# Group scores: two members' scaled weights in one TensorE load

## What was changed

For quads 0 to 123 the weights of two of the first six members lie next to each other, (0, 1), (2, 3) and (4, 5), and one load brings both as 64 columns; the matmul passes the members that either of the two needs. Each column tile is now 64 wide, so two groups of a quad run beside each other, and the other two lie to their right in columns ("halves"). This makes 272 member columns on 128 partitions where there were 267. Five columns of a group are surplus (four of a member with itself, one of a pair that is there already); GpSimd sets them to -30000 after the fetch. The gates come in pieces of 216, 216 and 136 columns. Sums and gates each go to two tensors in HBM. The last four quads keep the loads of 32 columns.

```diff
+    TWOS = tuple((a, a + 1 if a else 0) for a in range(0, XH, 2))
+    HALF_MEMBER = sum(G - m0 for _, m0 in TWOS)
+    BY_MEMBER = 2 * HALF_MEMBER
+    PIECE = -(-RINGED // QB)
...
                 def make_member_scores(quad):
                     block, at = divmod(quad, BLOCK)
                     col = 0
+                    if quad < QUADS - STEP:
+                        for a, m0 in TWOS:
+                            for half in range(2):
+                                for c in range(CH):
+                                    for odd in range(2):
+                                        t, g = 2 * half + odd, QB * at + 2 * half + odd
+                                        row = a * BG + 2 * g
+                                        two = scaled_w[:, block % 2, c, row:row + 2, :].rearrange("p x h -> p (x h)")
+                                        last = nc.tensor.matmul(
+                                            by_member[2 * CT * odd:2 * CT * (odd + 1),
+                                                      half * HALF_MEMBER + col:half * HALF_MEMBER + col + G - m0],
+                                            two, ringed[:, quad % STEP, c * QB + t, m0:G], start=(c == 0), stop=(c == CH - 1))
+                            col += G - m0
+                        return last
                     for a in range(XH):
                         for c in range(CH):
                             for t in range(QB):
                                 last = nc.tensor.matmul(by_member[CT * t:CT * (t + 1), col:col + G - 1 - a],
-                                                        scaled_w[:, block % 2, c, a * BG + QB * at + t, :],
+                                                        scaled_w[:, block % 2, c, (a - a % 2) * BG + 2 * (QB * at + t) + a % 2, :],
...
# GpSimd, in its loop over quads
+                    if quad == QUADS - STEP:
+                        pool.wait_ge(s_early, 16 * 4)
+                        for columns in MASKED:
+                            last = nc.gpsimd.memset(both[:, :, 0:FG - 1, columns], NEVER)
+                        last.then_inc(s_masked, 1)
                     multiply(quad)
...
# SyncE: the early fetch
-                              [(dst[:, 0:FG - 1, :], rows[0:whole, :].rearrange("(g p) w -> p g w", p=P))
-                               for dst, rows in ((all_gates, gate_rows), (all_sums, sum_rows))])
+                              [(dst[:, 0:FG - 1, c0:c1], rows[0:whole, 0:c1 - c0].rearrange("(g p) w -> p g w", p=P))
+                               for dst, rows, c0, c1 in in_hbm])
...
# SyncE: sums to HBM, in two DMAs
-                        sp.dma_start(sum_rows[QB * quad:QB * (quad + 1), :], here[:, 0:PAIRS]).then_inc(s_sumout[quad % 2], 16)
+                        sp.dma_start(sum_rows[QB * quad:QB * (quad + 1), 0:RINGED], here[:, BY_MEMBER:WIDE]
+                                     ).then_inc(s_sumout[quad % 2], 16)
+                        sp.dma_start(heads_of[0][:, 2 * quad:2 * (quad + 1), :],
+                                     here[:, 0:BY_MEMBER].rearrange("r (h w) -> r h w", h=2)).then_inc(s_sumout[quad % 2], 16)
...
# ScalarE: the heads are copied into the order of the pairs
-                        last = nc.scalar.copy(heads[:, later % 2, c, r0:r1], by_member[:, MEMBER:MEMBER + r1 - r0])
+                        last = nc.scalar.copy(heads_from(later, c, r0, r1), by_member[:, BY_MEMBER:BY_MEMBER + r1 - r0].rearrange("p (k x g) -> p k x g", x=2, g=BG))
...
-                        nc.scalar.activation(gates[:, step % 2, :], gates_of[:, 0:SEG], ACT.Tanh,
+                        nc.scalar.activation(gates[:, step % 2, :], gates_of[:, 0:STEP // TWO * PIECE], ACT.Tanh,
...
# ScalarE: the weighing waits for the masks
-                        act.wait_ge(s_early, 32)
+                        act.wait_ge(s_masked, 1)
```

More of the change, by code:

```diff
@@ L3, with group_scores_program @@
 from contextlib import ExitStack
-def group_scores_program(nc, r_group, table, p, w1, b1, w2, b2, sum_rows, gate_rows, out):
+def group_scores_program(nc, r_group, table, p, w1, b1, w2, b2, sum_rows, sum_heads, gate_rows, gate_heads, out):
     F32, I32 = mybir.dt.float32, mybir.dt.int32
@@ L49, in group_scores_program @@
     MEMBER = sum(G - 1 - a for a in range(XH))
+    TWOS = tuple((a, a + 1 if a else 0) for a in range(0, XH, 2))
+    HALF_MEMBER = sum(G - m0 for _, m0 in TWOS)
+    BY_MEMBER = 2 * HALF_MEMBER
+    SKIP = BY_MEMBER - MEMBER
+    MASKED = (slice(0, HALF_MEMBER + 1, HALF_MEMBER), slice(HALF_MEMBER + 1, HALF_MEMBER + 2)) + tuple(
+        slice(HALF_MEMBER + at, HALF_MEMBER + at + 1) for at in (G, G + G - TWOS[1][1]))
+    NEVER = -30000.0
     RING = G + ROWS
@@ L84, in group_scores_program @@
     TWO = 2
[L85 to L89, removed]
+    PIECE = -(-RINGED // QB)
+    RING_GATES = QB * PIECE
+    ROUNDS = (1, 0, 2)
+    GATE_DMAS = STEP // TWO * SEGS
+    WIDE = BY_MEMBER + RINGED
     TAIL = SEGS * CT
@@ L96, in group_scores_program @@
     assert D == CH * P and PAIRS == SEGS * SEG and GT * P == OB * G and 2 * QB * G == 3 * P and 1 + HID <= CT
-    assert RN % 2 == 0 and RINGED + MEMBER == PAIRS and BANK <= 512 and MEMBER + P <= 512 and CH * HEAD_ROWS <= 512
-    assert STEPS * STEP_B == B and TILE_ROWS == STEPS * 2 * GT and STEP // TWO * SIXTH == SEG and SIXTHS * SIXTH == PAIRS and TWO * SIXTHS == SEGS * QB and BLOCKS % 2 == 0
-    assert GATE_ROWS <= GATE_STRIDE and REST * PACK == P and BLOCKS % PACK == 0 and P == QB * BG and 2 * FG * PAIRS + MEMBER + 2 * BANK <= CH * HEAD_ROWS * CT
+    assert RN % 2 == 0 and RINGED + MEMBER == PAIRS and BANK <= 512 and BY_MEMBER + P <= 512 and CH * HEAD_ROWS <= 512
+    assert STEPS * STEP_B == B and TILE_ROWS == STEPS * 2 * GT and STEP // TWO * PIECE <= 512 and XH == 6 and RING_GATES >= 2 * BANK and BLOCKS % 2 == 0
+    assert GATE_ROWS <= GATE_STRIDE and REST * PACK == P and BLOCKS % PACK == 0 and P == QB * BG and 2 * FG * WIDE + MEMBER + 2 * BANK <= CH * HEAD_ROWS * CT
     assert ROWS_FIRST < min(ROWS_DVE + ROWS_DVE_LAST) and max(ROWS_DVE) < ROWS and FETCH_EARLY < QUADS - STEP
@@ L165, in group_scores_program @@
         scaled_w = scaled[:, :, :].rearrange("p b (c r h) -> p b c r h", c=CH, h=CT)
[L166 to L170, removed]
+        hidden = sb("hidden", [P, 2, BY_MEMBER + RING_GATES])
+        gates = sb("gates", [P, 2, STEP // TWO * PIECE])
+        both = scaled[:, 0, 0:2 * FG * WIDE].rearrange("p (a g w) -> p a g w", a=2, g=FG)
+        all_sums, all_gates = both[:, 0, :, :], both[:, 1, :, :]
+        last_hidden = scaled[:, 0, 2 * FG * WIDE:2 * FG * WIDE + MEMBER + 2 * BANK]
         last_gates = sb("last_gates", [TAIL, SEG])
@@ L217, in group_scores_program @@
         s_stat, s_last_stat, s_ratio = sem("s_stat"), sem("s_last_stat"), sem("s_ratio")
-        s_early, s_late = sem("s_early"), sem("s_late")
+        s_early, s_late, s_masked = sem("s_early"), sem("s_late"), sem("s_masked")
         s_last_sums = sem("s_last_sums")
@@ L236, in sums_out @@
             in_hbm = min(quad // 2 + 1, (QUADS - STEP) // 2)
-            return 16 * (in_hbm + SEGS * (quad // 2 + 1 - in_hbm))
+            return 16 * (2 * in_hbm + SEGS * (quad // 2 + 1 - in_hbm))
         with nc.Block() as block:
@@ L266, in _ @@
                 whole = P * (FG - 1)
+                in_hbm = ((all_gates, gate_rows, BY_MEMBER, WIDE), (all_sums, sum_rows, BY_MEMBER, WIDE),
+                          (all_gates, gate_heads, 0, BY_MEMBER), (all_sums, sum_heads, 0, BY_MEMBER))
+                heads_of = [rows.rearrange("(n o) (x w) -> (o x) n w", o=TWO, x=TWO) for rows in (sum_heads, gate_heads)]
                 def fetch(quads, steps, done, pieces):
@@ L285, in _ @@
                             sp.wait_ge(s_gateout[h], 16 * GATE_DMAS * ((STEPS - h) // 2))
-                            sp.wait_ge(s_sumout[h], 16 * (QUADS - STEP) // 2 + (16 * SEGS if h == 0 else 0))
-                        for dst, rows in ((all_gates, gate_rows), (all_sums, sum_rows)):
-                            sp.dma_start(dst[0:LATE, FG - 1, :], rows[whole:whole + LATE, :]).then_inc(s_late, 16)
+                            sp.wait_ge(s_sumout[h], 16 * (QUADS - STEP) + (16 * SEGS if h == 0 else 0))
+                        for dst, rows, c0, c1 in in_hbm:
+                            sp.dma_start(dst[0:LATE, FG - 1, c0:c1], rows[whole:whole + LATE, 0:c1 - c0]).then_inc(s_late, 16)
                     sp.wait_ge(s_hidden, quad + 1)
                     if quad < QUADS - STEP:
-                        sp.dma_start(sum_rows[QB * quad:QB * (quad + 1), :], here[:, 0:PAIRS]).then_inc(s_sumout[quad % 2], 16)
+                        sp.dma_start(sum_rows[QB * quad:QB * (quad + 1), 0:RINGED], here[:, BY_MEMBER:WIDE]
+                                     ).then_inc(s_sumout[quad % 2], 16)
+                        sp.dma_start(heads_of[0][:, 2 * quad:2 * (quad + 1), :],
```

(62 more changed lines are left out.)

## The computation

```python
first = jnp.sum(first_embed[group][..., 0], axis=1)
v = person_embed[group]                       # 512 x 48 x 256
iu, ju = np.triu_indices(G, k=1)
e = v[:, iu, :] * v[:, ju, :]                 # 512 x 1128 x 256
h = sigmoid(e @ W1 + b1)                      # HID = 30
a = sigmoid(h @ W2 + b2)[..., 0]
a_hat = softmax(a, axis=1)
second = einsum('bpd,bp,d->b', e, a_hat, p)
return sigmoid(first + second) * 2.0 - 1.0
```

## Baseline

| | |
|---|---|
| time, median of 3 runs | 774.39 us (774.06 to 780.76) |
| the profiled execution: time, span | 772.51 us, 770.8 us |
| VectorE busy | 735.4 us (95%) |
| TensorE matmul busy, matmuls | 711.5 us (92%), 22,520 |
| GpSimd busy | 696.9 us (90%) |
| ScalarE busy | 677.9 us (88%) |
| chain that ended last | TensorE 76%, ScalarE 10%, issue 7%, GpSimd 5% |

### Its profile

One profiled execution on the slowest core, in us unless ns is written; L12 is line 12 of the kernel. 1 busy time (PEld: TensorE's weight loads), 2 busy tenths in 40 slices (PEclk: granted clock), 3 DMA queues, 4 the chain that ended last, 5 costly groups with the idle time before them and its releaser, 6 DMA issues.

```text
span 770.8 us, 48863 instructions
## 1 busy us (share of the span) xinstructions
PE 711.5 (92%) x22520; PEld 472.6 (61%) x22520; DVE 735.4 (95%) x441; ACT 677.9 (88%) x1675; POOL 696.9 (90%) x362
## 2 busy tenths in 40 slices
PE   3798999999999999999989999999999999999895
PEld 2454666666666666666656656666666666655563
DVE  6989999999999999999999999999999999999896
ACT  3999989999998998999889889999998999999453
POOL 7997998999999999999999999999999999999884
PEclk9999999999999999999999999999999999999999
DMA  4222222222232222222222222222223222122702
GB/s 55 48 50 37 53 50 46 52 51 44 52 58 41 54 50 41 55 49 49 48 45 52 50 52 49 49 51 47 47 48 55 47 47 52 40 53 46 228 19 58
DMA packets 21892, 40.86 MB, mean 53 GB/s; under 512 B 10068, under 2 KB 13288, under 8 KB 21688
## 3 DMA queue, kind: packets, MB, share of 16 engines
q0 software_dynamic: 10368, 28.55, 21.5%
q1 hardware_dynamic: 9872, 9.19, 4.0%
q10 hardware_dynamic: 1448, 0.01, 0.1%
HBM read 33.17 MB, written 4.48 MB: 49 GB/s over the span
## 4 chain that ended last, share of the span: by engine, by line
PE 76%; ACT 10%; issue 7%; POOL 5%; DMA 1%; DVE 0%; another core or an unknown queue 0%; POOLq 0%; DVEq 0%
PE score L566 40%; PE by_member L578 18%; PE members L539 9%; ACT scaled L713 7%; PE gates_of L589 7%; POOL pairs L353 3%; PE by_member L539 2%; POOL gathered L322 2%; ACT hidden L753 1%; ACT hidden L755 1%; DMA heads_rows<-in_table_dram,heads_idx 1%; ACT ringed L703 0%; DMA raw_soon<-in_r_group_dram 0%; POOL heads_rows L336 0%; ACT ringed L704 0%
## 5 line engine op out<-in xcount | busy, mean ns | idle before, releaser
L473 DVE TENSOR_TENSOR pairs<-members,ringed 128x3696 f32<-128x3696 f32 x128 | 512.2, 4002 | 22.4 <-ACT ringed L704 12.8
L353 POOL TENSOR_TENSOR pairs<-ringed 128x1680 f32<-128x1680 f32 (+1 forms) x128 | 477.5, 3730 | 14.2 <-ACT ringed L704 6.4
L566 PE MATMUL score<-pairs,weights 128*32 128x431 f32 x4096 | 440.8, 529 | 7.6 <-issue 5.5
L713 ACT ACTIVATE scaled<-heads,weights 128x192 f32<-128x192 f32 (+1 forms) x992 | 422.2, 635 | 0.0
L578 PEld LDWEIGHTS by_member<-ringed,scaled 128*32 128x32 f32 x12288 | 173.1, 110 | 83.1 <-issue 64.5
L566 PEld LDWEIGHTS score<-pairs,weights 128*32 128x32 f32 x4096 | 144.1, 110 | 116.8 <-issue 107.6
L322 POOL DMA_INDIRECT gathered<-in_table_dram,person_idx x186 | 180.6, 971 | 38.4 <-issue 34.7
L578 PE MATMUL by_member<-ringed,scaled 128*32 128x46 f32 (+4 forms) x12288 | 181.7, 205 | 21.3 <-issue 16.4
L479 DVE TENSOR_TENSOR pairs<-members,ringed 128x1344 f32<-128x1344 f32 (+1 forms) x128 | 191.3, 1495 | 0.0
L753 ACT ACTIVATE hidden<-score,bias 128x862 f32<-128x862 f32 x127 | 127.1, 1001 | 18.3 <-PE score L566 17.9
L539 PEld LDWEIGHTS members<-ident,gathered 128*32 128x32 f32 x4096 | 115.1, 111 | 37.4 <-issue 22.2
(11 more groups left out here) (88 smaller groups left out, 92.5 us busy)
## 6 DMA issues: line engine op xcount, KB each, us to landing
gathered<-in_table_dram,person_idx POOLq DMA_INDIRECT x186, 3.6
sum_rows<-hidden SPq DMA_DIRECT2D x124, 17.6 KB
gate_rows<-gates SPq DMA_DIRECT2D x124, 11.8 KB
gate_rows<-gates SPq DMA_DIRECT2D x124, 5.9 KB
scaled<-gate_rows SPq DMA_DIRECT2D x1, 1692.0 KB, 9.7
scaled<-sum_rows SPq DMA_DIRECT2D x1, 1692.0 KB, 13.9
scaled<-gate_rows SPq DMA_DIRECT2D x1, 493.5 KB, 4.0
scaled<-sum_rows SPq DMA_DIRECT2D x1, 493.5 KB, 5.0
```

Source lines behind the costliest of these rows:

```text
L353: nc.gpsimd.tensor_tensor(rows_of(quad, k0, ROWS + 1 - k0), repeated(ringed[:, quad % STEP, :, XH:G], ROWS + 1 - k0), ring_from(quad, k0, ...
L473: nc.vector.tensor_tensor(rows_of(quad, 1, ROWS_FIRST), repeated(here[:, :, XH:G], ROWS_FIRST), ring_from(quad, 1, ROWS_FIRST), ALU.mult). ...
L566: last = nc.tensor.matmul(score[CT * t:CT * (t + 1), quad % 2, s, 0:BANK], weights[:, c, :], pairs[:, quad % 2, c, t, s * BANK:(s + 1) * B ...
L713: last = nc.scalar.activation(to, by, ACT.Copy, scale=weights[:, c, h:h + 1])
```

## Timing with the edit

Change in run time: +0.49%.

The kernel became slightly slower: 779.81 us median (777.30 to 783.59, 20 runs) against 776.58 us (772.00 to 780.76, 20 runs) for the kernel before, timed beside it. The ratio is 1.0049, 95% interval 1.0032 to 1.0066. The prediction was 765.4 us with a range to 778.

The account below looks back on a forecast made before the run. The prediction took VectorE to bound the steady part, closely followed by TensorE. From 774.4 us it took off 10 us of VectorE's recoverable idle time and added 1 us at the end: 765.4 us, between 757 and 778.

Parts of the forecast that it names:

- the 0.91 us forecast: TensorE, member scores of a quad: 272 columns at the ring scores' streaming rate need 0.91 us, 0.23 us less per quad.
- held by their number and not by their columns: TensorE's small member matmuls: 12 ns each, 1.14 us a quad, where streaming their 267 columns would need 0.89 us.
- The rival in the prediction: TensorE: 64-column loads no longer hidden add 0.65 us a quad, 0.4 net, ending near 810 us; chance of slower 0.16.
- 1.14 us: TensorE, a quad's 96 member matmuls before the change, at 12 ns each, without the 0.55 us issue stall.
- the other half of the forecast: TensorE: with fewer instructions to bring in, fewer issue stalls; one of 0.55 us was read amid a quad's member matmuls.
- The argument from the transposes: TensorE, against the rival: 32 transposes in 0.66 us, at 96 columns on average, hide their loads almost wholly.
- The cap: VectorE's idle time before its long multiply, 11.3 us of 600, limits the gain to about 15 us; 10 taken.
- The end of the kernel: About 1 us lost: GpSimd waits for the early fetch before masking and multiplying, and the fetch comes in four pieces.

## Review

### Why the prediction was wrong

**The main cause.** With weight loads of 64 columns a column tile needs 58 ns for each matmul, where the 45 columns behind the load stream in 38, so the member scores are paced by their loads: 29 ns from one matmul to the next where the kernel before needed 10, and 1.53 us in every quad where the kernel before took 0.96 without stalls and 1.39 on average. With the loads narrowed to 32 columns in the same two tiles, and nothing else changed but the second member left out, the pace fell to 20 ns and the kernel to 764.7 us, 0.9845 of the kernel before (0.9798 to 0.9892). With the wide loads kept and half of the streamed columns left out the pace stayed at 29 ns and the time at 778.6 us, 1.0028 of the kernel before (0.9997 to 1.0059).

**The step that failed** is the 0.91 us forecast for the new member scores of a quad. It counted the streaming of their columns alone and put the longer load of 64 columns at nothing, as if hidden; 1.53 us were measured. It rested on the reading that the small matmuls are "held by their number and not by their columns", so that half as many would save time. That was read from one piece of the chain, 48 matmuls in 0.57 us, 12 ns each. In a denser stretch of the same trace, 73 matmuls in 0.93 us, the pace is (0.93 - 0.205) / 72 = 10.1 ns, or 40 ns for each of the four tiles, and 44.5 columns stream in 37 ns. Between stalls their pace was already close to what they streamed, so fewer of them could save little but stalls. No run passed fewer columns behind loads of 32.

**How the pace comes about.** The longer of two times, load and stream, accounts for all the readings on one tile: 58 ns in the new kernel (two tiles at 29 ns) whether 45 or 22 columns stream, 40 ns with loads of 32 in two tiles, 40 ns in the kernel before with four. The records give 28 ns for 32 further columns (138 against 110 ns); if a load is proportional to its columns, that makes an estimated 56 ns for 64 and 28 for 32. The first is longer than 38 ns of streaming and the second is hidden under it. The runs show that the width of the load sets the pace. That it does so by the load's duration, and not by something else in a tile of 64 columns, is argued from these numbers and was not tried by itself. The Trainium skill, "TensorE: Matmul & The Clock Gate", section "LDWEIGHTS (loading the stationary operand)", prices a load by its columns P alone, at about P / 1.2 ns, which makes an estimated 53 ns for 64 columns. The traces agree in the difference, 28 ns for 32 further columns where that price gives 27; the recorded lengths, 110 and 138 ns, are longer.

**The rival in the prediction had the mechanism and nearly the size on TensorE**, and the wrong total. It said that a wide load might no longer be hidden, which would add 0.65 us to the 0.91 us: 1.56, where 1.53 was measured, net 0.4 us a quad. From that it made 810 us, and does not say how (0.4 us in 124 quads is 50 us, not 36). The kernel lost only 3.2 us by the medians. The 0.4 us counted from 1.14 us, which leaves the stalls out: on average the member scores of the kernel before took 1.39 us, so they grew by 0.14. And the other half of the forecast held: with 48 member instructions for 96 the issue stalls went. Between 100 and 700 us TensorE was idle for 23.1 us before, some 18.5 of it in issue stalls, and for none after. All in all TensorE's busy time rose from 5.50 to 5.79 us a quad (576.9 and 600.0 us of the 600). Of these 0.29 us, 0.22 went into its idle time, and the quad grew from 5.72 to 5.79 us. The argument from the transposes, whose loads were hidden almost wholly, did not bear on the case: they load 32 columns and stream 96 on average.

**The change of width** was not in the sum. Loads of 32 columns begin beneath the scores of the ring; the first wide load starts 0.70 us after the load before it ended, and the scores behind the wide matmuls take 1.58 us where they took 1.48 to 1.49. That is about 0.1 us a quad. "TensorEngine Tiling (Array Packing)" of the Trainium skill, under Key Properties, says that changing the tiling mode drains TensorE. The late first load agrees with it, but no run here separates the change of width from the longer load.

**The cap held as a ceiling, and not in the way that was said.** The prediction read VectorE's 11.3 us of idle time as room for 10 to 15 us. The two kernels with loads of 32 columns and 48 member matmuls, in two tiles and in four, ended 11 us and 10 us under the kernel before by the medians (8 and 7 us by the profiled executions). They differ by under 1 us from each other although the second is 27 us less busy on TensorE, so a still faster TensorE gave nothing more. But VectorE's idle time hardly shrank, to 9.3 and 9.9 us, and the chain that ended last ran mostly through GpSimd, 39% and 42% of the span. From VectorE's long multiply of quad 16 to that of quad 112 the kernel before took 549.2 us and these two 546.2 and 546.0; most of their gain lies outside that stretch. That its size fell into the range is in part luck.

**The end of the kernel** was put at 1 us of loss. GpSimd waits there for the early fetch, as said:

```profile
742.54 0.22 POOL L404 MEMSET scaled<- 128x12 f32 x4 [5.64 <-DMA scaled<-sum_heads]
```

That the layout, the masks and the extra DMAs cost anything in all is not borne out: with the wide loads cut in two and all of that kept, the kernel took 772.6 us, 0.9945 of the kernel before (0.9912 to 0.9978). From the start of VectorE's long multiply of quad 123 to the end, the kernel before took 47.3 us and the new one 44.0, in one profiled execution each. So there the end gained 3.3 us, and the 7.8 us that the new kernel lost came before it. The kernel before had an issue stall of 3.78 us on TensorE at 723.6 us, some 5 us after its early fetch was issued, and the new one has none there; that this makes the difference was not tried.

### What to carry to other kernels

Merging two weight loads into one of twice the width saves instructions but not load time, and it halves the number of tiles whose streams hide it. Before widening, compare the load of the new width with what streams behind it on one tile, and take the longer. Judge the pace of small matmuls from the densest stretch, times the number of column tiles, before calling them bound by their number. A stall that goes with the number of instructions costs time of its own, and a kernel that loses it may hide a large new cost behind a small change in time.

### What the runs showed of the hardware

Halving the streamed columns from 45 to 22 behind 64-column loads left the pace of 29 ns as it was, so behind these loads a tile had a floor of 58 ns that the shorter stream did not go under. Between 100 and 700 us TensorE's issue stalls came to some 18.5 us with 22,520 matmul instructions in the whole kernel, and to none with 16,568 in the new kernel (2.2 us with as many in four tiles of 32 columns); with the wide loads cut in two, so 96 member matmuls a quad again, they were back at 22.2 us. The bytes on the queue of kind "instruction" fell from 2.90 to 2.13 MB, and were 2.90 again with the loads cut in two. That the stalls are waits for instructions is not shown.
